# Four recurrences of eight moved among the expert slots, part 1's sorted rows loaded in two pieces, small statistics work moved to POOL

## The diff under test

Recurrences 4 to 7 leave the stretch before the slots. Each takes four slots: in the first three, one projection each goes through PSUM bank 5 (keep, gate, value), and ScalarE's tanh empties the bank before the next; the value product and the scan follow the third, the turn the fourth. So the turn of recurrence 7 lies behind slot 15 (before: behind slot 4). `SPLIT_AT`, the slot at which POOL's splitting of w13 starts, becomes 18 (before: 2). DVE makes the four pieces of `w0_rest` between and before the scans 2 and 3, and the groups of part 1's tiles after them. The rows of part 1 are loaded as slots 9 to 11 and 12 to 34. POOL makes the token numbers with an iota, and of each layer norm the negated mean and the variance plus the constant, which DVE made. `homes` goes.

```diff
-LATE = 2
-TURN_AFTER = (2, 4)
+LATE = 4
+EARLY = SEQS - LATE
+VISITS = 4
...
+SOON = FULL + 3
...
-SPLIT_AT = 2
+SPLIT_AT = VISITS * LATE + 2
...
-            for h, n in enumerate((slice(0, FULL), slice(FULL, SORTED))):
-                sp.wait_ge(scattered[h], 16 * PT[h])
+            for h, n in enumerate((slice(0, FULL), slice(FULL, SOON), slice(SOON, SORTED))):
+                if h < PARTS:
+                    sp.wait_ge(scattered[h], 16 * PT[h])
                 sp.dma_start(sorted_sb[:, n, :], rows_t[:, n, :]).then_inc(sorted_in[h], 16)
...
                 pool.wait_ge(s["vars"], q + 1)
                 part = slice(q * TPS, (q + 1) * TPS)
+                pool.tensor_scalar(var[:, part], mv[:, part, 1], LN_EPS, None, ALU.add).then_inc(s["rstd_at"], 1)
+                pool.tensor_scalar(nmr[:, part], mv[:, part, 0], -1.0, None, ALU.mult).then_inc(s["rstd_at"], 1)
+                pool.wait_ge(s["rstd_at"], 3 * q + 2)
                 pool.tensor_tensor(rstd[:, part], var[:, part], minus_half[:, :], ALU.pow).then_inc(s["rstd_at"], 1)
...
             def scales(k):
                 pool.wait_ge(s["c_var"], k + 1)
                 wait(pool, "c_xn", k)
+                pool.tensor_scalar(var1[:, :], mv1[:, :, 1], LN_EPS, None, ALU.add).then_inc(s["c_rstd"], 1)
+                pool.tensor_scalar(nmr1[:, :], mv1[:, :, 0], -1.0, None, ALU.mult).then_inc(s["c_rstd"], 1)
+                pool.wait_ge(s["c_rstd"], 4 * k + 2)
...
+            def late_tanh(q, i):
+                par = q % 2
+                act.wait_ge(s["late_mm"], 3 * (q - EARLY) + i + 1)
+                if i == 0:
+                    act.wait_ge(s["rec_scan"], q - 1)
+                    nc.scalar.activation(td[:, par, :], ps[:, 5, :], ACT.Tanh, bias=a0bh[:, 2:3],
+                                         scale=0.5).then_inc(s["rec_keep"], 1)
+                    act.wait_ge(s["rec_keep"], 2 * q + 1)
+                    nc.scalar.activation(td[:, par, :], td[:, par, :], ACT.Identity, bias=half[:, 0:1],
+                                         scale=0.499).then_inc(s["rec_keep"], 1)
+                if i == 1:
+                    nc.scalar.activation(tg[:, par, :], ps[:, 5, :], ACT.Tanh, bias=a0bh[:, 0:1],
+                                         scale=0.5).then_inc(s["rec_gate"], 1)
+                if i == 2:
+                    nc.scalar.activation(tv[:, par, :], ps[:, 5, :], ACT.Tanh, bias=a0b[:, 1:2]).then_inc(s["rec_act"], 1)
...
+            def late_project(q, i):
+                if i == 0:
+                    pe.wait_ge(s["rec_act"], EARLY)
+                    pe.wait_ge(s["rec_out"], q)
+                if i == 1:
+                    pe.wait_ge(s["rec_keep"], 2 * q + 1)
+                if i == 2:
+                    pe.wait_ge(s["rec_gate"], q - EARLY + 1)
+                c = (2, 0, 1)[i]
+                pe.matmul(ps[:, 5, :], a0w[:, c * P:(c + 1) * P],
+                          xnT[:, q * SEQ:(q + 1) * SEQ], start=True, stop=True).then_inc(s["late_mm"], 1)
...
-            for q in range(3, SEQS - 1):
+            for q in range(3, EARLY):
                 rec_project(q)
                 rec_turn(q - 2)
                 if q == 3:
                     fuse_weights()
+            rec_turn(EARLY - 2)
...
             turn_rows_late(0)
-            rec_project(SEQS - 1)
-            pe.wait_ge(s["rec_act"], SEQS - 1)
+            pe.wait_ge(s["rec_act"], EARLY)
             pe.wait_ge(s["w0_split"], GROUPS)
             gate(0, 0)
             up(0, 0)
-            rec_turn(SEQS - LATE - 1)
+            rec_turn(EARLY - 1)
...
             turn_rows_late(1)
+            late_project(EARLY, 0)
             for n in range(1, SORTED):
                 if n == FULL - 1:
                     pe.wait_ge(s["group_ready"], PARTS)
                     pe.wait_ge(sorted_in[1], 16)
+                if n == SOON - 1:
+                    pe.wait_ge(sorted_in[2], 16)
...
                 late_slot(n)
-                for i in range(LATE):
-                    if n == TURN_AFTER[i]:
-                        rec_turn(SEQS - LATE + i)
+                if n < VISITS * LATE:
+                    q, i = EARLY + n // VISITS, n % VISITS
+                    if i < 3:
+                        late_project(q, i)
+                    else:
+                        rec_turn(q)
...
-                link(last)
-                nc.vector.tensor_scalar(nmr[:, tiles.start:tiles.stop], mv[:, tiles.start:tiles.stop, 0], -1.0, None, ALU.mult)
-                nc.vector.tensor_scalar(var[:, tiles.start:tiles.stop], mv[:, tiles.start:tiles.stop, 1], LN_EPS, None,
-                                        ALU.add).then_inc(s["vars"], 1)
+                last.then_inc(s["vars"], 1)
...
             stats(7)
-            homes()
             usable(0)
...
             slots(1)
-            groups_of_tiles(FULL, SORTED, steps[0:1, :], step_by[:, :])
-            for q in range(2, SEQS - LATE):
+            rest_of_w0(0)
+            rest_of_w0(1)
+            rec_value(2)
+            rec_scan(2)
+            rest_of_w0(2)
+            dve.wait_ge(s["fused"], 1)
+            nc.vector.tensor_copy(vg_w[:, 0:P], ps[:, 7, 0:P])
+            nc.vector.tensor_copy(bv_wo[:, :], ps[:, 7, P:2 * P]).then_inc(s["fused_out"], 1)
+            rest_of_w0(3)
+            for q in range(3, EARLY):
                 rec_value(q)
                 rec_scan(q)
...
+            groups_of_tiles(FULL, SORTED, steps[0:1, :], step_by[:, :])
...
                 late_slot(n)
-                if n == FULL:
+                if n == SOON:
+                    dve.wait_ge(sorted_in[2], 16)
                     homes_of(FULL, SORTED)
-                for i in range(LATE):
-                    if n == 2 * i:
-                        rec_value(SEQS - LATE + i)
-                    if n == 2 * i + 1:
-                        rec_scan(SEQS - LATE + i)
+                if n < VISITS * LATE and n % VISITS == 2:
+                    rec_value(EARLY + n // VISITS)
+                    rec_scan(EARLY + n // VISITS)
```

More of the change, by code:

```diff
@@ L51 @@
 ON_DVE = (1, 2)
-LATE = 2
-TURN_AFTER = (2, 4)
+LATE = 4
+EARLY = SEQS - LATE
+VISITS = 4
 WARM = 8
-REC_BANKS = (SEQS - LATE) * (6,) + LATE * (5,)
+REC_BANKS = EARLY * (6,) + LATE * (5,)
+SOON = FULL + 3
 BANKS = (0, 1, 7)
@@ L72 @@
 ATT_EPS = 1e-6
-MAGIC = float(1 << 23)
+MAGIC = float(3 << 22)
 C_ID, C_LOWER, C_CAUSAL, C_ONES = (i * P for i in range(4))
@@ L138, in gated_recurrent_moe_two_layers @@
         home_f = sb("home_f", [P, SORTED])
+        token_no = sb("token_no", [P, SORTED])
         away = sb("away", [P, SORTED])
-        place_no = sb("place_no", [P, 1])
+        token_i = sb("token_i", [P, SORTED], I32)
         group = sb("group", [1, SORTED], I32)
@@ L173, in gated_recurrent_moe_two_layers @@
         group_f = sb("group_f", [1, SORTED])
-        past = sb("past", [P, SORTED, STEPS])
+        past = sb("past", [1, SORTED, STEPS])
         usum = sb("usum", [P, most, GROUPS])
@@ L252, in gated_recurrent_moe_two_layers @@
             rec_mm rec_act rec_keep rec_x rec_scan rec_turned rec_out fused fused_out
-            w0_rounded w0_split f_turned f_xT f_xr f_gate f_up f_sg f_h f_hT f_hTs f_down f_y
+            numbered late_mm rec_gate w0_rounded w0_split f_turned f_xT f_xr f_gate f_up f_sg f_h f_hT f_hTs f_down f_y
             c_gy c_var c_rstd c_xn c_turned c_xT c_round c_rest w13_split c_q c_k c_relu c_expq c_qkT
@@ L258, in gated_recurrent_moe_two_layers @@
         x_in = [sem(f"x_in{q}") for q in range(SEQS)]
-        sorted_in = [sem(f"sorted_in{h}") for h in range(PARTS)]
+        sorted_in = [sem(f"sorted_in{h}") for h in range(PARTS + 1)]
         y_home = [sem(f"y_home{h}") for h in range(PARTS)]
@@ L376, in _ @@
             pool.memset(step_by[:, GROUPS - 1:2 * GROUPS:GROUPS], float(D0 * (1 - GROUPS))).then_inc(s["pool_const"], 1)
+            pool.iota(token_i[:, :], pattern=[[P, SORTED]], base=1, channel_multiplier=1).then_inc(s["numbered"], 1)
+            pool.wait_ge(s["numbered"], 1)
+            pool.tensor_copy(token_no[:, :], token_i[:, :]).then_inc(s["numbered"], 1)
+            pool.wait_ge(s["numbered"], 2)
+            pool.tensor_copy(rows[:, :, P + EPG], token_no[:, 0:TILES]).then_inc(s["numbered"], 1)
             for q in range(SEQS):
@@ L381, in _ @@
                 part = slice(q * TPS, (q + 1) * TPS)
+                pool.tensor_scalar(var[:, part], mv[:, part, 1], LN_EPS, None, ALU.add).then_inc(s["rstd_at"], 1)
+                pool.tensor_scalar(nmr[:, part], mv[:, part, 0], -1.0, None, ALU.mult).then_inc(s["rstd_at"], 1)
+                pool.wait_ge(s["rstd_at"], 3 * q + 2)
                 pool.tensor_tensor(rstd[:, part], var[:, part], minus_half[:, :], ALU.pow).then_inc(s["rstd_at"], 1)
-                pool.wait_ge(s["rstd_at"], q + 1)
+                pool.wait_ge(s["rstd_at"], 3 * q + 3)
                 pool.tensor_tensor(nmr[:, part], nmr[:, part], rstd[:, part], ALU.mult).then_inc(s["rstds"], 1)
```

(40 more changed lines are left out.)

## The computation

```python
xn = _layernorm(x, axis=-1)
# layer 0, recurrence: one scan over 512 tokens per sequence
g = einsum('bsd,ed->bse', xn, Wg) + bg
v = einsum('bsd,ed->bse', xn, Wv) + bv
d = einsum('bsd,ed->bse', xn, Wd) + bd
a = 0.001 + 0.998 * sigmoid(d)
s = scan_causal(sigmoid(g) * tanh(v), a)          # h = a_t * h + x_t
# layer 0, experts: each token goes to one group of 4; a group is 2 experts, each 128 -> 256 -> 128
macro_scores = sigmoid(xf @ macro_w)              # the best group is kept
h = silu(einsum('td,edf->tef', xf, gate_w)) * einsum('td,edf->tef', xf, up_w)
out = einsum('te,tef,efd->td', w, h, down_w)
x = x + s * silu(out)
xn = _layernorm(x, axis=-1)
# layer 1: linear attention with state over chunks of 128, then 8 experts (top 2) and a shared one
x = x + attention(xn) * silu(moe(xn))
```

## The kernel as it stood

| | |
|---|---|
| median of 3 runs | 400.53 us (397.55 to 400.77) |
| profiled execution, its own time | 400.15 us |
| its span | 398.2 us |
| PE busy | 379.3 us (95%) |
| DVE busy | 269.9 us (68%) |
| ACT busy | 224.5 us (56%) |
| POOL busy | 220.7 us (55%) |
| chain that ended last, by engine | PE 67%, DVE 15%, ACT 8%, issue 4%, DMA 4% |
| slot 0's gate starts on PE | 59.35 us |
| first instruction after the wait for part 1's rows | 85.26 us |
| first gate of layer 1's experts | 167.41 us |
| PE busy in 60 to 70, 80 to 90 us | 8.36, 8.28 us of 10 |
| PE busy in 90 to 110, 110 to 130 us | 20.00, 20.00 us of 20 |

### Its profile

How to read it: one execution, slowest core, us unless ns; L and a number is a source line. 1 busy time by engine, 2 the same in 40 slices (tenths; PEclk the granted TensorE clock), 3 DMA queues, 4 the chain that set the end, 5 groups by cost and what they waited for, 6 DMA issues and landing times.

```text
span 398.2 us, 6279 instructions
## 1 busy us (share of the span) xinstructions
PE 379.3 (95%) x1853; PEld 280.3 (70%) x1853; DVE 269.9 (68%) x755; ACT 224.5 (56%) x447; POOL 220.7 (55%) x214
## 2 busy tenths in 40 slices
PE   7989898989999998999999999999999999999995
PEld 5675436879898887877677677667677676776772
DVE  5987995425343645459679689599597697766573
ACT  3493995544545477678574574664654734823321
POOL 4427787666532452356737638539458268267352
PEclk9666999999999999999999999999999999999999
DMA  7998311430013000060540510600601501404100
GB/s 223 245 290 344 103 47 50 129 114 21 26 34 96 21 20 21 21 233 28 207 113 1 184 57 0 240 0 3 239 0 30 211 0 47 193 0 168 74 26 27
DMA packets 26400, 38.70 MB, mean 97 GB/s; under 512 B 2640, under 2 KB 22608, under 8 KB 23936
## 3 DMA queue, kind: packets, MB, share of 16 engines
q1 hardware_dynamic: 24224, 33.87, 26.2%
q0 software_dynamic: 2144, 4.44, 3.3%
HBM read 29.22 MB, written 9.08 MB: 96 GB/s over the span
## 4 chain that ended last, share of the span: by engine, by line
PE 67%; DVE 15%; ACT 8%; issue 4%; DMA 4%; POOL 1%; POOLq 0%; DVEq 0%; ACTq 0%
PE ps L967 11%; PE ps L958 7%; PE ps L956 7%; PE ps L957 6%; PE ps L858 6%; PE ps L838 4%; PE ps L840 3%; PE ps L839 3%; PE ps L868 3%; PE ps L942 3%; PE ps L779 3%; DMA sorted_sb<-sorted_rows 3%; PE ps L895 2%; DVE score L1394 2%; DVE pr L1391 2%
## 5 line engine op out<-in xcount | busy, mean ns | idle before, releaser
L440 POOL TENSOR_TENSOR gu<-gu 128x512 f32<-128x512 f32 x64 | 84.2, 1320 | 86.4 <-DVE gu L1470 81.2
L956 PE MATMUL ps<-xc_round,w_round 128*128 128x512 f32 x144 | 82.8, 575 | 0.6 <-DVE gu L1458 0.5
L654 ACT ACTIVATE gu<-gu 128x512 f32<-128x512 f32 x64 | 40.3, 630 | 75.2 <-DVE gu L1470 75.1
L967 PE MATMUL ps<-gu,w2s 128*128 128x512 f32 x144 | 73.5, 593 | 0.5 <-POOL gu L440 0.5
L404 POOL DMA_INDIRECT home_y<-sorted_sb,home x35 | 34.2, 976 | 53.9 <-ACT sorted_sb L581 48.4
L958 PE MATMUL ps<-xc_round,w_rest 128*128 128x512 f32 x144 | 56.9, 395 | 0.0
L1470 DVE TENSOR_TENSOR gu<-ps,w_raw 128x512 f32<-128x512 f32 x64 | 43.8, 687 | 19.0 <-PE ps L958 18.4
L957 PE MATMUL ps<-xc_rest,w_round 128*128 128x512 f32 x144 | 56.4, 392 | 0.0
L1320 DVE TENSOR_TENSOR sx_rest<-ps,sx_round 128x128 fp32r<-128x128 f32 x35 | 10.2, 291 | 54.5 <-ACT sx_round L567 54.4
L394 POOL DMA_INDIRECT sorted_rows<-sorted_sb,slot x32 | 35.2, 1100 | 16.5 <-issue 8.8
L576 ACT COPY h0T<-ps 128x512 f32<-128x512 f32 x35 | 20.6, 588 | 42.2 <-PE ps L868 42.1
(11 more groups left out here) (202 smaller groups left out, 766.5 us busy)
## 6 DMA issues: line engine op xcount, KB each, us to landing
w_raw<-score_rows SPq DMA_DIRECT2D x8, 1024.0 KB, 5.5
sorted_sb<-score_rows SPq DMA_DIRECT2D x4, 1024.0 KB, 4.7
w0d<-score_rows SPq DMA_DIRECT2D x4, 1024.0 KB, 6.9
sorted_rows<-zero_rows SPq DMA_DIRECT2D x1, 2358.0 KB, 18.3
xa<-in_x SPq DMA_DIRECT2D x8, 256.0 KB, 5.0
w_raw<-in_gate_up SPq DMA_DIRECT2D x1, 2048.0 KB, 15.2
xnT<-home_y SPq DMA_DIRECT2D x8, 256.0 KB, 5.5
out_x<-xa SPq DMA_DIRECT2D x7, 256.0 KB, 2.4
```

The costliest lines, as they stand in the source:

```text
L440: pool.tensor_tensor(gu[:, e % RING, 1, :], gu[:, e % RING, 0, :], gu[:, e % RING, 1, :], ALU.mult).then_inc(s["m_h"], 1)
L654: nc.scalar.activation(gu[:, e % RING, 0, :], gu[:, e % RING, 0, :], ACT.Silu).then_inc(s["m_sg"], 1)
L956: pe.matmul(bank, w13_round[:, c], xc_round[par][:, :], start=True, stop=False)
L967: pe.matmul(ps[:, 3, :], w2s[:, w * P:(w + 1) * P], gu[:, e % RING, 1, :], start=(e == 0), stop=(e == E1)).then_inc(s["m_y"], 1)
```

## Measured

The kernel now needs 4.4% more time.

The changed kernel takes 417.47 us (median of 10 runs, 416.56 to 419.91), the kernel before 400.61 us on the same chips (10 runs). The ratio is 1.044, 95% interval 1.041 to 1.047: 4.4% slower. The profiled execution has a span (first to last instruction) of 415.7 us, before 398.2, so 17.5 us are to be found.

The account below looks back on a forecast made before the run. The prediction took TensorE to set the pace from 59.35 us: 400.5 us plus 5 us net slot work, 4 us for POOL's late start and 0 for statistics gave 409.5 us, range 402 to 416 us.

Parts of the forecast that it names:

- The work among the slots: TensorE's expert slots: four projections and two more turns added, less earlier slot 0 and vanished idle, 5.0 us later by slot 16.
- the forecast's 5.0: Net delay by slot 16: 11.9 us of added TensorE work less 6.9 us from earlier slot 0 and vanished idle.
- POOL's late start: POOL brings results home only after the last turn, near 113 us instead of 75.3 us; 4 us added.
- The statistics moved to POOL are small and mostly hidden: 0: Layer norm statistics that POOL makes instead of VectorE: small, mostly hidden, 0 us added.
- Two value products and scans off VectorE's path: Ahead of slot 0: removing them, 0.68 + 1.22 us each, starts slot 0 3.6 us earlier, near 55.8 us.
- The projections' 11.0 us: Among the slots: four projections of 2.74 us, which before ran while TensorE waited for VectorE, add 11.0 us.
- the turns' 0.9 us: Among the slots: two more recurrence turns of 0.45 us each add 0.9 us.
- the idle time that was to vanish, 3.3 us: TensorE's idle of 1.6 us (60 to 70 us) and 1.7 us (80 to 90 us) may go.
- The strongest way to the other side: Slot 0 starts still earlier by 2 to 3 us, projections fill gaps shown as busy; the kernel takes 397 us.

## Looking back

### Why the prediction was wrong

It forecast 409.5 us; the kernel takes 417.47 us. The direction and the two large mechanisms were right. One term that the forecast set to nothing, one that it sized too small and one that it did not have make up the difference.

**The main cause of the slowdown** is the move of four recurrences in among TensorE's expert slots (35 batches of 128 sorted rows, handled one after another). It acts in two ways, which together make up 12.0 of the 17.5 us by which the traced execution is longer. Up to slot 21 the move costs 5.0 us net, since TensorE does work there that it used to do while it waited. In slots 21 to 28 it costs 7.0 us more: POOL brings results home only when the last recurrence is done, and with its start put back the slots took 5.0 us less. The rest is 2.5 us at the front, 1.7 us of low clock in the first slots, and 1.4 us behind slot 28 whose cause stays open.

**The work among the slots: as forecast.** Twelve matmul groups for the projections (0.86 us each, 10.3 us) and the recurrences' turns (transposes, 1.4 us more) moved to where TensorE was already never idle: of the chain of waits from 62 to 118 us, 18.9% is projections, and all but 1.3% is TensorE's own. Slot 0 to slot 21 grew from 64.5 to 74.9 us. Against that, 2.8 us of idle time in the slots vanished, and slot 0 came nearer. In sum 10.3 + 1.4 - 2.8 - 3.9 = 5.0 us, the forecast's 5.0; adding the front's 2.5 and the clock's 1.7 gives 9.2 us by slot 21, where 9.0 was measured. With POOL's start, the statistics and the clock all mended, the kernel still takes 1.7% more than before. When, on top of that, 7/8 of the late projections' columns were left out, slots 0 to 21 shrank by 4.2 us, not by the 9 us of matmul time taken away, since the recurrences' tanh, product and scan then held the turns. So the projections bind, and the moved recurrences would bind the slots a few microseconds later if they did not.

**The term that was sized too small: POOL's late start.** The step "brings results home only behind slot 15, so the first normalisation comes 10 us later; I add 4 us" had the mechanism right. POOL began at 117.45 us (forecast 113), reached the first scales at 153.1 us (forecast 150), the first `gy_silu` (ScalarE's silu of the results brought home) came at 141.5 us (forecast 139), and the normalisation 14.8 us later than before; slots 21 to 28 took 7.0 us more, where 4 had been added. With POOL bringing results home from the start, and nothing else changed, the kernel took 412.15 us: the ratio fell from 1.044 to 1.0305, 5.4 us. Of the 7.0 us, 5.0 went with that; 1.3 of these were not waiting itself but the low clock that followed TensorE's stop of 3.92 us. 2.0 us stayed, as idle time of TensorE in slot 26 and around the first normalisation, for which ScalarE still waited 1.18 us for POOL's scales; what holds POOL there was not tried alone.

**The step that failed: "The statistics moved to POOL are small and mostly hidden: 0".** They are small and not hidden. POOL's loop over the eight sequences grew from 1.47 to between 2.02 and 2.09 us each. With the first layer norm's two instructions back on VectorE, and nothing else changed, the second router tanh came 4.25 us sooner, everything up to slot 28 came 4.2 to 4.3 us sooner, and the kernel took 413.54 us, a ratio of 1.0353 against 1.044 (3.5 us). The forecast called them small and asked neither who waits for POOL's loop nor how near it was to setting the pace: before, POOL had 0.18 us to spare in a round, and the two instructions start 0.31 us apart. VectorE's normalisations at 9.13 and 11.26 us waited 0.96 and 1.01 us for it. About half of the 4.25 us, 2.2, lies in TensorE's early work, which ran at a granted clock of 0.50 instead of 0.70 to 0.88; the traces show the two together, and no run parted them.

**The term that was missing: the clock.** The forecast let slot 0 start sooner and left TensorE idle for it without a price. After gaps of 4.75 and 4.30 us the granted clock was 0.50, and slot 0 and its turn ran at 1.2 GHz. With useless matmuls in the gaps the clock stayed at 1.00 and slots 0 to 21 took 1.7 us less in the trace; the timed gain, 1 us, lies within the intervals.

**What held.** Two value products and scans off VectorE's path were to bring slot 0 forward by 3.6 us: from the second router tanh to slot 0's gate it took 23.0 us instead of 26.9, 3.9 us less, and the front's 2.5 us ate most of it. The projections' 11.0 us were 10.3 us; the turns' 0.9 us were 1.4; the idle time that was to vanish, 3.3 us, fell by about 2.8 us. The strongest way to the other side did not show: the front came later, not sooner, and the slots were as busy as they looked, since from 70 to 130 us TensorE's busy time is the whole stretch.

### What to carry to other kernels

Work moved to "hide it" must go where its engine waits; TensorE had idle time ahead of slot 0 and next to none among the slots, so the projections cost their full 10.3 us there. When an event moves later, look for everyone who waits for it in order: here a wait that guards a buffer for one kind of work (splitting w13, the second layer's weights) stood ahead of another kind that did not need it, and 14 results piled up behind it. Moving the wait behind them gave back 5.4 us. A tiny instruction on an engine whose loop feeds the others costs its start-to-start time, not its busy time, once for each round; two of them cost 3.5 us of the kernel here.

### What the runs showed of the hardware

Two POOL instructions on 128x4 elements, busy 0.24 and 0.23 us, lengthened a dependent loop by 0.55 to 0.62 us each round; the same two on VectorE took 0.15 us. The Trainium skill (GPSIMD Engine Reference, "2.1 Instruction dispatch") tells of an indirect call in each core for every instruction; the rows here bear out a high floor (128x4 elements in 0.23 us), not its parts. POOL issued indirect DMAs back to back 1.27 us apart, 0.96 us busy and 0.30 us between. Of TensorE's clock: after it had stood still for 4.75 and 4.30 us ahead of slot 0 the granted clock was 0.50, and after 3.92 us at the first normalisation it was 0.50 from 158 to 160 us. With that last stop cut to 0.84 us, in the kernel in which POOL starts early, it stayed at 1.00. In the traces the lower clock cost 1.7 us in the first case and 1.3 us in the second.
